# Four graph layers: layer 2 as two passes over 49 chunks each, one over the edges sorted by destination and one over the edges sorted by source

### What does this kernel compute?

```python
src = concatenate([s0, d0, loop]);  dst = concatenate([d0, s0, loop])
proj = (x @ W).reshape(num_nodes, 4, 32)
scores = leaky_relu(einsum('ehd,hd->eh', proj[src], attn_src) + einsum('ehd,hd->eh', proj[dst], attn_dst), 0.2)
seg_max = segment_max(scores, dst);  exp_ = exp(scores - seg_max[dst])
attn = exp_ / segment_sum(exp_, dst)[dst]
out = segment_sum(proj[src] * attn[..., None], dst).reshape(num_nodes, 128) + bias
x = layernorm(x + elu(out))
```

### What was edited?

The sort no longer writes the merged list. It writes `rec_d` as before and a list by source, `rec_s` (25,088 slots of two words). One lookup, one reduction on DVE and one of three indirect DMAs per 128 edges go.

Layer 2 runs as two stages, 49 chunks each. The first (`l2d`) walks `rec_d` and handles the edges that come in by destination; the second (`l2s`) walks `rec_s`. A new table `big` (50,000 rows of 528 words) holds per node the results of layers 2 and 3 and, in its right half, what layer 2 needs as the node's own row. The first stage puts its partial result and the logarithm of its denominator into that half, as if they were the node's own part, and scatters whole 528-word rows; the second gathers the half as its own row and writes it again with the final result. The dense pass stores 264 words per node into `big`, beside the 272 words into `row2`. `Finish` and layer 3 read and write `big` where they used the output table; rows there are 132 words, not 128.

```diff
+UNIT = D + 4
+BIG, BIG_P = 4 * UNIT, 2 * UNIT
 build_isolated
                         store(w2, "row2", T.row2, row2[:, w2.slot], ac_["row"])
+                        store(w2, "big", T.big[:, BIG_P:BIG], row2[:, w2.slot, :, ROW2_P:ROW2], ac_["row"])
...
                             act.wait_ge(stored["row2"][t2.slot], t2.landed(16, 1))
+                            act.wait_ge(stored["big"][t2.slot], t2.landed(16, 1))
 build_sort, GpSimd
-                        for i, (table, lo, hi, bound) in enumerate(((T.rec_c, W_DST, W_DST + 2, bound_c),
-                                                                    (T.rec_d, 0, REC_X, bound_d),
-                                                                    (T.rec_c, W_SRC, W_SRC + 2, bound_c))):
+                        for i, (table, lo, hi) in enumerate(((T.rec_d, 0, REC_X), (T.rec_s, W_SRC, W_SRC + 2))):
 build_sort, TensorE
-                    mm(here[0], dst_row, running[:, c.slot % 2, 0, :], start=True, stop=True)
-                    mm(here[1], dst_row, base[:, 1, :], start=True, stop=False)
-                    mm(here[1], lift[:, :], oh_quot[:, s, 0, :], start=False, stop=True)
-                    mm(here[2], src_row, running[:, c.slot % 2, 1, :], start=True, stop=False)
-                    mm(here[2], lift[:, :], oh_quot[:, s, 1, :], start=False, stop=True).then_inc(looked, 1)
+                    for k in range(2):
+                        mm(here[k], oh_row[:, gr.slot, k, t:GE:GT], running[:, c.slot % 2, k, :], start=True, stop=False)
+                        last = mm(here[k], lift[:, :], oh_quot[:, s, k, :], start=False, stop=True)
 build_sort, VectorE
-                    v.tensor_tensor_reduce(junk[:, c.slot % 2, :], ps_look[0][c.slot % 2][0:LE, 0:NQ],
-                                           oh_quot[:, c.slot % 4, 0, :], 1.0, rank[:, gr.slot, 0, t:t + 1], ALU.mult, ALU.add,
-                                           found[:, t:t + 1]).then_inc(selected, 1)
 Finish (layer 0)
-        F = Finish(P, nc, g, w, T.row2[:, ROW2_P:ROW2_D], (T.x34[:, 0, :], T.x34[:, 1, :]))
+        F = Finish(P, nc, g, w, T.big[:, BIG_P:BIG_P + 2 * D], (T.big[:, 0:UNIT], T.big[:, UNIT:2 * UNIT]))
 build_layer2
-    n = g.EC // CH
+    n = g.ED // CH
...
                         S.gather(pool, c, 0, other, halves, bound2, gathered)
-                        S.gather(pool, c, 1, own, T.row2, bound, gathered)
+                        S.gather(pool, c, 1, landing, own_table, bound, gathered)
...
-                        S.scatter(pool, c, out, x34, bound, scattered)
+                        S.scatter(pool, c, own, into, bound, scattered)
...
+                            ac(log_total[:, :, :], total[:, :, :], ACT.Ln).then_inc(ac_["log"], 1)
...
+                        if not by_src:
+                            v.scalar_tensor_tensor(self_raw, joint[:, :, :], 5.0, joint[:, :, :], ALU.mult, ALU.min)
 build_program
-        order = ["iso", "sort", "l0", "l1", "l2", "l3"]
+        order = ["iso", "sort", "l0", "l1", "l2d", "l2s", "l3"]
```

More of the change, by code:

```diff
@@ L471, in build_isolated @@
         x_loaded = P.sems("x_loaded", R)
-        stored = {k: P.sems("stored_" + k, R) for k in ("x1", "y1", "row2")}
+        stored = {k: P.sems("stored_" + k, R) for k in ("x1", "y1", "row2", "big")}
         pe_ = {k: P.sem("pe_" + k) for k in ("xT", "z", "x2T", "w")}
@@ L508, in store @@
                         sp.wait_ge(sem, c.count())
+                        hold(sp, w)
                         if isinstance(c.i, int) and c.i == n - 1:
@@ L520, in _ @@
                     sp.wait_ge(xs_stored[s], 16 * turns(groups, s, GR))
-                for name in ("x1", "y1", "row2"):
+                for name in ("x1", "y1", "row2", "big"):
                     for s in range(R):
@@ L745, in build_sort @@
         oh_row = P.sb("oh_row", [128, 2, 2, GE])
-        junk = P.sb("junk", [LE, 2, NQ])
         junk2 = P.sb("junk2", [LE, 2, LE])
@@ L749, in build_sort @@
         rank = P.sb("rank", [LE, 2, 2, GT])
-        found = P.sb("found", [LE, GT])
         found_a = P.sb("found_a", [LE, 2, 2, GT])
-        at = P.sb("at", [LE, 2, 3, GT], I32)
+        at = P.sb("at", [LE, 2, 2, GT], I32)
         out_d = P.sb("out_d", [LE, 2, GT, REC_X], I32)
         pad = P.sb("pad", [1, REC_X], I32)
-        ps_look = [[P.ps(f"look{k}{s}") for s in range(2)] for k in range(3)]
+        ps_look = [[P.ps(f"look{k}{s}") for s in range(2)] for k in range(2)]
         ps_run = [P.ps(f"run{k}") for k in range(2)]
@@ L759, in build_sort @@
         sums_ready, pre_done, base_ready = P.sem("sums_ready"), P.sem("pre_done"), P.sem("base_ready")
-        oh_ready, updated, run_copied, looked, selected, summed = (
-            P.sem(s) for s in ("oh_ready", "updated", "run_copied", "looked", "selected", "summed"))
+        oh_ready, updated, run_copied, looked, summed = (
+            P.sem(s) for s in ("oh_ready", "updated", "run_copied", "looked", "summed"))
         row_ready, row_used, rec_ready = P.sem("row_ready"), P.sem("row_used"), P.sem("rec_ready")
@@ L780, in _ @@
                 n_pads = 0
-                for table, width, slots in ((T.rec_c, 2, g.EC), (T.rec_d, REC_X, g.ED)):
+                for table, width, slots in ((T.rec_s, 2, g.ED), (T.rec_d, REC_X, g.ED)):
                     for row in (0, slots + 1):
@@ L805, in step @@
                     if c.slot_used():
-                        sp.wait_ge(scattered[c.slot], c.landed(16 * 3 * GT, 1))
+                        sp.wait_ge(scattered[c.slot], c.landed(16 * 2 * GT, 1))
                     hold(sp, w)
@@ L843, in _ @@
                 nc.gpsimd.memset(zeros[:, 0:1], 0.0).then_inc(made, 1)
-                bound_c, bound_d, bound = pool.to_reg(g.EC + 1), pool.to_reg(g.ED + 1), pool.to_reg(N - 1)
+                bound_e, bound = pool.to_reg(g.ED + 1), pool.to_reg(N - 1)
                 node_vec = A["node_vec"].rearrange("(n a) -> n a", a=1)
@@ L853, in step @@
                     for t in range(GT):
-                        for i, (table, lo, hi, bound) in enumerate(((T.rec_c, W_DST, W_DST + 2, bound_c),
-                                                                    (T.rec_d, 0, REC_X, bound_d),
-                                                                    (T.rec_c, W_SRC, W_SRC + 2, bound_c))):
+                        for i, (table, lo, hi) in enumerate(((T.rec_d, 0, REC_X), (T.rec_s, W_SRC, W_SRC + 2))):
                             pool.indirect_dma_start(table, bass.IndirectOffsetOnAxis(ap=at[:, c.slot, i, t:t + 1], axis=0),
-                                                    out_d[:, c.slot, t, lo:hi], None, bounds_check=bound, oob_is_err=False)\
+                                                    out_d[:, c.slot, t, lo:hi], None, bounds_check=bound_e, oob_is_err=False)\
                                 .then_inc(scattered[c.slot], 16)
@@ L861, in _ @@
                 for s in range(2):
-                    pool.wait_ge(scattered[s], 16 * 3 * GT * turns(TT // GT, s, 2))
+                    pool.wait_ge(scattered[s], 16 * 2 * GT * turns(TT // GT, s, 2))
             @block.tensor
@@ L877, in _ @@
                 pe.wait_ge(sums_ready, 1)
-                mm(ps_look[2][0][:, 0:2], below[:, :], row_sum[:, :], start=True, stop=True).then_inc(pre_done, 1)
+                mm(ps_look[1][1][:, 0:2], below[:, :], row_sum[:, :], start=True, stop=True).then_inc(pre_done, 1)
                 pe.wait_ge(base_ready, 1)
-                mm(ps_run[0][:, 0:NQ], w["ident"][:, :], base[:, 0, :], start=True, stop=True)
-                mm(ps_run[1][:, 0:NQ], w["ident"][:, :], base[:, 0, :], start=True, stop=False)
-                mm(ps_run[1][:, 0:NQ], w["ident"][:, :], hist[:, 0, :], start=False, stop=True).then_inc(updated, 1)
+                for k in range(2):
+                    last = mm(ps_run[k][:, 0:NQ], w["ident"][:, :], base[:, k, :], start=True, stop=True)
+                last.then_inc(updated, 1)
                 def step(cs):
@@ L896, in step @@
                     if c.has(2):
-                        pe.wait_ge(selected, c.count(2))
                         pe.wait_ge(summed, c.count(2))
                     here = [ps[c.slot % 2][0:LE, 0:NQ] for ps in ps_look]
-                    dst_row, src_row = (oh_row[:, gr.slot, k, t:GE:GT] for k in range(2))
-                    mm(here[0], dst_row, running[:, c.slot % 2, 0, :], start=True, stop=True)
-                    mm(here[1], dst_row, base[:, 1, :], start=True, stop=False)
-                    mm(here[1], lift[:, :], oh_quot[:, s, 0, :], start=False, stop=True)
-                    mm(here[2], src_row, running[:, c.slot % 2, 1, :], start=True, stop=False)
-                    mm(here[2], lift[:, :], oh_quot[:, s, 1, :], start=False, stop=True).then_inc(looked, 1)
+                    for k in range(2):
+                        mm(here[k], oh_row[:, gr.slot, k, t:GE:GT], running[:, c.slot % 2, k, :], start=True, stop=False)
```

(104 more changed lines are left out.)

45 lines of the change are left out of this document (21 added, 24 removed).

### What did one profiled run look like?

How to read it: one execution, slowest core, us unless ns; L and a number is a source line. 1 busy time by engine, 2 the same in 40 slices (tenths; PEclk the granted TensorE clock), 3 DMA queues, 4 the chain that set the end, 5 groups by cost and what they waited for, 6 DMA issues and landing times. The chain is left out here.

```text
span 5413.0 us, 77115 instructions
## 1 busy us (share of the span) xinstructions
PE 3901.0 (72%) x16238; PEld 2635.9 (49%) x16238; DVE 3808.8 (70%) x13605; ACT 2837.7 (52%) x7650; POOL 3650.8 (67%) x3584
## 2 busy tenths in 40 slices
PE   3999867778777999957777455555555553888886
PEld 2777514555543444426666455555555553444443
DVE  3999797667666888855554577777777774777776
ACT  2999604545444666645554344444444443555554
POOL 3655255777774666647776677777777775677775
PEclk9999889998987889877776555555555555888888
DMA  5888501222226777743332333333333332122221
GB/s 86 308 299 299 196 0 48 74 68 74 68 64 190 226 215 217 204 114 81 91 91 75 65 76 76 75 75 76 74 76 75 75 76 53 44 50 47 50 48 33
DMA packets 951715, 572.38 MB, mean 106 GB/s; under 512 B 565280, under 2 KB 821409, under 8 KB 951464
## 3 DMA queue, kind: packets, MB, share of 16 engines
q1 hardware_dynamic: 794656, 333.77, 23.8%
q0 software_dynamic: 131712, 235.73, 14.9%
q10 hardware_dynamic: 25116, 0.60, 0.3%
HBM read 297.61 MB, written 302.68 MB: 111 GB/s over the span
## 5 line engine op out<-in xcount | busy, mean ns | idle before, releaser
L1130 POOL DMA_INDIRECT x<-l_out,l_to x784 | 800.2, 1021 | 310.7 <-issue 231.4
L1833 PE MATMUL l_ps_cols<-l_pick,l_over 128*128 128x4 f32 x784 | 180.8, 301 | 535.8 <-DVE l_y L2002 533.6
L1124 POOL DMA_INDIRECT l_xs<-x,l_of x392 | 404.7, 1032 | 186.9 <-issue 113.2
L857 POOL DMA_INDIRECT rec_c<-sort_out_d,sort_at x392 | 395.6, 1009 | 188.7 <-issue 115.5
L1833 PEld LDWEIGHTS l_ps_cols<-l_pick,l_over 128*128 128x128 f32 x784 | 220.5, 341 | 551.7 <-issue 492.8
L1124 POOL DMA_INDIRECT l_other<-row,l_of x392 | 396.5, 1011 | 129.5 <-issue 118.9
L1124 POOL DMA_INDIRECT l_own<-row,l_of x392 | 391.0, 997 | 119.5 <-issue 118.0
L1124 POOL DMA_INDIRECT l_xd<-y,l_of x196 | 234.8, 1198 | 220.6 <-DVEq L1110 174.9
L927 ACT ACTIVATE sort_running<-sort_run 128x391 f32<-128x391 f32 x390 | 172.4, 494 | 377.5 <-PE sort_run L891 377.5
L536 POOL DMA_INDIRECT iso_xs<-x,w_ends x196 | 199.5, 1018 | 229.1 <-issue 130.4
L1853 PE MATMUL l_ps_step<-l_differ,l_spread_score 128*128 128x128 f32 x784 | 295.7, 481 | 75.8 <-ACT l_spread_score L1877 75.8
(11 more groups left out here) (395 smaller groups left out, 13350.3 us busy)
## 6 DMA issues: line engine op xcount, KB each, us to landing
row<-iso_row SPq DMA_DIRECT2D x98, 544.0 KB, 3.8
l_f_row<-row SPq DMA_DIRECT2D x48, 1024.0 KB, 6.6
x<-l_f_y SPq DMA_DIRECT2D x96, 512.0 KB, 4.7
iso_x_in<-x SPq DMA_DIRECT2D x98, 256.0 KB
x<-iso_x SPq DMA_DIRECT2D x98, 256.0 KB, 2.2
y<-iso_y SPq DMA_DIRECT2D x98, 256.0 KB, 3.0
sort_key_row<-keys SPq DMA_DIRECT2D x98, 256.0 KB, 3.7
l_rec<-rec_d SPq DMA_DIRECT2D x49, 296.0 KB
```

The lines of the kernel that those rows point to most:

```text
L857: pool.indirect_dma_start(table, bass.IndirectOffsetOnAxis(ap=at[:, c.slot, i, t:t + 1], axis=0), out_d[:, c.slot, t, lo:hi], None, bounds ...
L1124: pool.indirect_dma_start(out[:, c.slot, t, :], None, table, bass.IndirectOffsetOnAxis(ap=self.of[:, c.slot, which, t:t + 1], axis=0), bou ...
L1130: pool.indirect_dma_start(table, bass.IndirectOffsetOnAxis(ap=self.to[:, c.slot, t:t + 1], axis=0), rows[:, c.slot, t, :], None, bounds_ch ...
L1833: mm(over_rows[:, t, :], over[:, k, ts], pick[:, :], start=True, stop=True)
```

### How long did it take before?

| what | before |
|---|---|
| time, median of 3 | 5413.01 us (5410.77 to 5430.59) |
| profiled execution: time, span | 5414.66 us, 5413.0 us |
| dense pass, about | 80 to 640 us |
| sort, about | 640 to 1610 us |
| layer 0, about | 1615 to 2390 us |
| layer 1, about | 2395 to 2960 us |
| layer 2, about | 2960 to 4560 us |
| layer 3, about | 4565 to 5413 us |
| busy over the span | PE 72%, DVE 70%, POOL 67%, ACT 52% |

### Faster or slower?

Faster: a run takes 0.93% less time than it did.

The changed kernel takes 5365.64 us (median of 4, 5362.53 to 5369.04), the kernel before 5411.93 us (median of 4): a ratio of 0.9907, 95% interval 0.9884 to 0.9929, so 0.9% faster. The forecast was 5383 us.

The account below looks back on a forecast made before the run. GpSimd's issuing was taken to bound the sort and layer 2, and DMA the changed dense pass; -225 + 70 + 115 + 10 = -30 us gave 5383 us, 8 times in 10 between 5315 and 5450.

Parts of the forecast that it names:

- GpSimd's issuing set the sort before: Sort: bound by GpSimd issuing 31 indirect DMAs per 40 us, 1.29 us each; no other engine passes 82%.
- the sort would save 225 us: Sort: a 512-edge group falls from twelve issues to eight, less 0.7 us for hand-over; 49 x 4.6 = 225 us saved.
- stays under GpSimd: Sort: PE loses one lookup, about 3.8 of its 12.7 us per group, and so stays below GpSimd's time.
- the dense pass would grow by 115 us: Dense pass: the extra 52.8 MB store makes the stage DMA-bound and adds about 115 us; 180 us if short pieces move worse.
- 165 us of DMA time: Dense pass: the extra store takes 150 us of DMA time at 352 GB/s, taken as 165 for shorter pieces.
- 520 us less 440 of DMA time: Dense pass: some 440 us of DMA time already lie in a stretch of 520 us, before the extra store.
- the second pass of layer 2 would cost 70 us: Layer 2: issue count and rate stay; the new seam costs 70 us, about 34 lost there and about as much refilling the pipeline.
- the first pass's smaller work on DVE and ACT was off the path: Layer 2, first pass: less work on DVE and ACT saves nothing; the rate stays at 15.5 us per chunk.
- The gap between the passes: Layer 2 seam: 65 us between last and next first gather, 24 scatters filling 31, so about 34 us lost.
- the wider rows of Finish: Finish: its wider rows may cost 10 us more.
- Layers 1 and 3 as unchanged: Layers 1 and 3: forecast change of 0 us each.

### Why was the prediction right, and where its terms were wrong?

The kernel became 0.9% faster because the sort lost one of its three indirect DMAs per 128 edges: its main part fell from 816.1 to 657.3 us, by 159, and that pays for 35 us in the dense pass, 65 us for layer 2 as two passes and about 12 us in layer 0.

*That GpSimd's issuing set the sort before.* Right. With the third DMA put back alone the main part took 811.5 us and the kernel 5509.54 us; with the removed lookup and reduction put back alone the main part took 689.9 us. Of the 159 us the DMA alone is worth 126 and the compute alone 5; the 28 that remain need both gone. (TensorE's granted clock differed between these runs, 0.98 of full speed in the one with 689.9 us and 0.89 in the changed kernel, so the 126 and the 28 hold for these runs and not at one clock.)

*That the sort would save 225 us.* Too large by 66. The step that failed was to take the next limit from busy times: a group of 512 edges was to take GpSimd's eight issues, 10.5 us, and 0.7 us for the hand-over between groups, as PE "stays under GpSimd". (Eight issues of the 1.29 us it used are 10.3 us, and twelve 15.5, not 15.8; that makes the saving some 7 us smaller.) PE did stay under it, with 10.0 us of busy time in a group, but no engine was the next limit. A group took 12.8 us instead of 11.2, with GpSimd idle for over 2 us of it, for two waits in line: DVE stood at the end of a group for ACT's last sums, and at its start for key rows whose load the SP queue sent only after an older scatter had landed. Moving the records later alone left the main part at 655.0 us, as the other wait grew from 50 to 117 us; the key rows loaded earlier gave 615.3; both together 558.5 us and a kernel of 5262.31 us, with GpSimd full at 31 issues in 40 us. The granted clock averaged 0.88, 0.91 and 0.96 in these three; how much of the gain goes through it stays open. Both waits stood in the profile before too, at no cost while GpSimd was full. Groups of instructions of the kernel before, 880 to 1560 us:

```profile
L1003 DVE TENSOR_SCALAR sort_lane_row<-sort_key_row 128x1024 int32<-128x1024 int32 x42 | 30.0, 714 | 94.6 <-DMA sort_key_row<-keys 94.6
...
L1038 DVE CAST sort_at<-sort_found 128x4 int32<-128x4 f32 x42 | 9.0, 215 | 70.2 <-ACT sort_junk_a L937 70.2
```

*That the dense pass would grow by 115 us.* Too large by 80, though the size of the added transfer was about right: with the same store made a second time the stage grew by another 157 us, and the forecast had 165 us of DMA time. What failed was the room that the DMA engines had left. It was taken as 520 us less 440 of DMA time, and the sum implies another 30 us for parts that can't be filled. The stage took 568 us, with those parts already in it, so 48 us were counted twice. And the ceiling was read as 296/0.84 = 352 GB/s, while the dense pass then moved 371 GB/s at a share of 1.02: 605 us at 352 is 574 at 371, another 31 us. With both put right, 574 + 30 - 568 is 36 us, against 34.8 measured; this is worked out after the result, and its 165 and 30 are still the forecast's estimates. The trace gives the same without them: the changed stage moved 350 GB/s over 602.5 us, 210.9 MB, which are 568 us at 371 GB/s. So the bytes would just have fitted into the old stage's 568 us, and the growth is what could not be filled, 34 us, most of it in the first 40 us, which moved 157 GB/s.

*That the second pass of layer 2 would cost 70 us, and that the first pass's smaller work on DVE and ACT was off the path.* Right in sum: 64.8 us, at an unchanged rate of 30 to 31 issues per 40 us. The gap between the passes lost 40 us where 34 were taken. Filling the pipeline again was taken to lose as much once more, but GpSimd waited only 8.0 us there; a longer drain at the end of the second pass (9 us) and smaller pieces make up the rest. So this sum is nearer than its parts.

*That the wider rows of Finish, the dense pass inside layer 0, may cost 10 us.* About right: layer 0 took 762.5 us in the one trace of before and 768.6 to 778.4 in seven traces of the changed one.

*Layers 1 and 3 as unchanged.* Open in part. Layer 3 took 841.5 to 862.4 us in seven traces of the same layer 3 code, so +12 there shows nothing. Layer 1, whose code is the same, took 569.0 to 579.1 us in those seven and 582.1 before; why isn't known.

So the total came within 17 us by luck: two errors of opposite sign, 66 and 80 us.

### What carries over to other kernels?

When a stage is held by one engine, the busy times of the others are a floor for what comes next and no more: look for waits that cost nothing yet, and follow each back through the queue that issues its DMA. A load that needs nothing should not stand in a queue behind one that waits for another engine's result, and where two waits stand in line, taking either away alone may show little: in this sort the records moved later gave 2 us and the key rows loaded earlier 42, both together 99. To price an added transfer, take the whole stage's bytes at the highest rate a run shows against the whole stage's time, edges included on both sides.

### What did the runs show of the hardware?

The time to issue an indirect DMA of 128 rows hardly depends on the rows' length. From the page of the changed kernel, rows of 2112 bytes and of 8 bytes:

```profile
L1124 POOL DMA_INDIRECT big<-l2d_own,l2d_to x196 | 198.7, 1014 | 82.4 <-issue 56.4
...
L860 POOL DMA_INDIRECT rec_s<-sort_out_d,sort_at x196 | 200.1, 1021 | 65.5 <-issue 65.2
```

Both take 1.0 us, and 0.3 us to the next. So in layer 2, where GpSimd is the limit, scattering 2112 bytes a row in place of 1024 left the rate at 30 issues in 40 us, against 31.

The records' DMA share goes past 1: 1.02 to 1.04 in every 40 us of the changed dense pass from 160 to 640 us, at 370 to 382 GB/s. The Trainium skill, page "HBM Reference", section "Specifications (TRN2)", gives about 358 GB/s per core when both cores of a pair stream and about 425 for one alone; this kernel runs on one core, and its 370 to 382 GB/s lie above the shared figure, as the page says of a core alone, and below the 425.
